# Per-head attention units in one unrolled stream, and a fourth row buffer in a routed-expert stage

## The edit

- The attention is unrolled on every engine as one stream of 64 units; a unit is two steps (the two key groups of one half of the head rows). The scores of both groups are issued interleaved, one unit ahead, also across pairs.
- `values` holds a 64-column slice of V still and moves the transposed probabilities (128 columns), so that its result is already the transposed output: `turn_o` and `o_sb` go. The two groups of a unit write to partitions 0 to 63 and 64 to 127 of the same bank. Normalization moves ahead of the transpose: a multiplication of the 128x320 probabilities per step.
- The logits come from `oT` and a folded weight (`wo` times the router weight), made once ahead of the attention by 16 transposes and 16 small matmuls; `turn_y` and the copy `yT` go. The query scale and its sign are folded into the norm weights, so that the separate `nmx` instruction of each step goes.
- The probabilities and their transposes have four buffers each in place of two; keys and values are gathered per sequence into a ring of four. The list entries of a pair are written five pairs later, and the index copies on GpSimd go.
- In the tile stage four buffers take the rows in place of three, and a fetch is issued three tiles ahead in place of two. The clearing of these buffers goes.

```diff
-        y_in = again("y_in", "kv_t00", (P, 3, 2 * T))
+        y_in = [again(f"y_in{r}", "kv_t00", (P, 2 * T), at=r * 2 * T * 4) for r in range(3)] + [again("y_in3", "wo", (P, 2 * T))]
...
+                for q in range(2, B):
+                    p, b = q // 2, q % 2
+                    if q >= KVB:
+                        pool.wait_ge(o_ps, q - KVB + 1)
                     pool.sem_inc(taken, 1)
-                    gather_cache(pool, u)
-                    pool.wait_ge(kv_gathered[u], use * GATHERS + 16 * 4)
+                    gather_cache(pool, q)
...
+                    pool.wait_ge(kv_gathered[q % KVB], q // KVB * GATHERS + 16 * 2)
...
-                    if i >= 3:
-                        pool.wait_ge(z_ready, i - 2)
+                    if i >= ROWS:
+                        pool.wait_ge(z_ready, i - ROWS + 1)
...
-                    fetch(first_tile)
-                    fetch(first_tile + 1)
+                    for i in range(first_tile, first_tile + ROWS - 1):
+                        fetch(i)
                     for i in range(first_tile, end):
-                        if i + 2 < end:
-                            fetch(i + 2)
+                        if i + ROWS - 1 < end:
+                            fetch(i + ROWS - 1)
                         give(i)
...
+                def score(n):
+
+                    p, b, gp = n // 4, n // 2 % 2, n % 2
+                    if b == 0:
+                        pe.wait_ge(qT_ready, p * 2 + gp + 1)
+                    pe.wait_ge(kT_ready, p * 4 + 2 * b + gp + 1)
+                    if n >= 1:
+                        pe.wait_ge(sm_ready, 2 * n)
+                    for i, (q, k) in enumerate(((qT_hi, kT_hi), (qT_hi, kT_lo), (qT_lo, kT_hi))):
+                        for g in range(2):
+                            rows = slice(g * HD, (g + 1) * HD)
+                            mm = pe.matmul(bk(g)[:, 0:KEYS], q[rows, gp, b, :, :].rearrange("p h t -> p (h t)"), k[rows, b, gp, :],
+                                           start=(i == 0), stop=(i == 2))
+                    mm.then_inc(score_ps, 1)
+
...
+                def values(s):
+
+                    p, b, gp, g = s // 8, s // 4 % 2, s // 2 % 2, s % 2
+                    pe.wait_ge(pT_ready, s + 1)
+                    if s % 8 == 0 and p >= 1:
+                        pe.wait_ge(oT_ready, p)
+                    v = (G + 2 * gp + g) * HD
+                    for c, rows in enumerate(KCH):
+                        mm = pe.matmul(bk(4)[g * HD:(g + 1) * HD, (2 * b + gp) * P:(2 * b + gp + 1) * P], kv_t[(2 * p + b) % KVB][0:rows, c, v:v + HD],
+                                       pT[0:rows, s % TURNED, c, :], start=(c == 0), stop=(c == NCH - 1))
+                    if s % 4 == 3:
+                        mm.then_inc(o_ps, 1)
+
+                def logits(p):
+
+                    pe.wait_ge(oT_ready, p + 1)
+                    for k in range(KT):
+                        mm = pe.matmul(bk(7)[:, 0:E], oT[:, k, :, :].rearrange("p b t -> p (b t)"), wr[:, k, :], start=(k == 0), stop=(k == KT - 1))
+                    mm.then_inc(lg_ps, 1)
...
+                for n in range(KT):
+                    for k in range(KT):
+                        mm = pe.transpose(bk(n)[:, k * P:(k + 1) * P], wo[:, k, n * P:(n + 1) * P], ident[:, :])
+                    mm.then_inc(woT_ps, 1)
+                turn_q(0)
+                pe.wait_ge(woT_ready, KT)
+                for k in range(KT):
+                    for n in range(KT):
+                        mm = pe.matmul(bk(4)[:, k * E:(k + 1) * E], woT[:, n, k * P:(k + 1) * P], route_w[:, n, :], start=(n == 0), stop=(n == KT - 1))
+                mm.then_inc(wr_ps, 1)
...
+                for n in range(UNITS):
+                    p, at, more = n // 4, n % 4, n // 4 + 1 < PAIRS
+                    if at == 2 and more:
+                        pe.wait_ge(kT_ready, p * 4 + 4)
+                        if p >= 1:
+                            pe.wait_ge(lg_read, p)
+                        turn_k(p + 1, 0)
+                    if at == 3 and more:
+                        pe.wait_ge(kT_ready, p * 4 + 6)
+                        turn_k(p + 1, 1)
+                    if n + 1 < UNITS:
+                        score(n + 1)
+                    if at == 2 and more:
+                        if p >= 1:
+                            pe.wait_ge(y_ready, p)
+                        turn_q(p + 1)
+                    turn_p(2 * n)
+                    turn_p(2 * n + 1)
+                    if n >= 1:
+                        values(2 * n - 2)
+                        values(2 * n - 1)
+                    if at == 1 and p >= 1:
+                        pe.wait_ge(kT_ready, p * 4 + 4)
+                        if p >= 2:
+                            places(p - 2)
+                        logits(p - 1)
+                        project_o(p - 1)
...
+                def masked(s):
+                    dve.wait_ge(score_ps, s // 2 + 1)
+                    if s >= PROBS:
+                        dve.wait_ge(pT_ps, s - PROBS + 1)
+                    dve.wait_ge(mask_step, s // 4 * 2 + 2)
+                    dve.sem_inc(gated_read, 1)
+                    dve.tensor_tensor_reduce(prob[:, s % PROBS, :], bk(s % 2)[:, 0:KEYS], mask[:, s // 4 % 2, :], 1.0, MASKED,
+                                             ALU.add, ALU.min, mx[:, s % 8:s % 8 + 1]).then_inc(sm_ready, 1)
+
+                def normalize(s):
+                    dve.wait_ge(prob_ready, s + 1)
+                    dve.reciprocal(rinv[:, s % 8:s % 8 + 1], rsum[:, s % 8:s % 8 + 1]).then_inc(rinv_step, 1)
+                    dve.wait_ge(rinv_step, s + 1)
+                    dve.tensor_scalar(prob[:, s % PROBS, :], prob[:, s % PROBS, :], rinv[:, s % 8:s % 8 + 1], None,
+                                      ALU.mult).then_inc(prob_scaled, 1)
```

More of the change, by code:

```diff
@@ L132, in bass_adaln_ffn_kernel @@
         route_w = place("route_w", (P, KT, E))
-        idx_c = [place(f"idx_c{u}", (P, 2 * NCH), I32) for u in range(2)]
-        idx_n = [place(f"idx_n{u}", (P, 2 * NCH), I32) for u in range(2)]
+        wr = place("wr", (P, KT, E))
         keep_at = sbuf_map[0]
@@ L308, in bass_adaln_ffn_kernel @@
         sbuf_map[0] = wT_at
-        kv_t = [[place(f"kv_t0{b}", (P, NCH, T)) for b in range(2)]]
+        kv_t = [place(f"kv_t0{b}", (P, NCH, T)) for b in range(2)]
         assert sbuf_map[0] <= xc_at
@@ L348, in bass_adaln_ffn_kernel @@
         sbuf_map[0] = stage_at + STAGES * PIECE * E * 4
-        kv_t.append([place(f"kv_t1{b}", (P, NCH, T)) for b in range(2)])
+        kv_t += [place(f"kv_t1{b}", (P, NCH, T)) for b in range(2)]
+        KVB = len(kv_t)
         qT_hi = place("qT_hi", (P, 2, 2, 2, C), F32R)
@@ L541, in bass_adaln_ffn_kernel @@
         taken = sem("taken")
-        idx_copied = sem("idx_copied")
-        kv_gathered = [sem(f"kv_gathered{u}") for u in range(2)]
+        kv_gathered = [sem(f"kv_gathered{u}") for u in range(KVB)]
         early_loaded = [sem(f"early_loaded{k}") for k in range(4)]
@@ L546, in bass_adaln_ffn_kernel, with gather_cache, gather_new @@
         early_ready = sem("early_ready")
[L548 to L568, removed]
+        def gather_cache(pool, q):
+            for c in range(2):
+                at = q * NCH + c
+                pool.indirect_dma_start(kv_t[q % KVB][:, c, :], None, kv_cache,
+                                        bass.IndirectOffsetOnAxis(own_cache[:, at:at + 1], 0),
+                                        bounds_check=POOL_ROWS - 1, oob_is_err=False).then_inc(kv_gathered[q % KVB], 16)
+        def gather_new(pool, q):
+            for c, rows in enumerate(KCH):
+                at = q * NCH + c
+                pool.indirect_dma_start(kv_t[q % KVB][0:rows, c, :], None, kv_dram,
+                                        bass.IndirectOffsetOnAxis(own_new[0:rows, at:at + 1], 0),
+                                        bounds_check=TOK - 1, oob_is_err=False).then_inc(kv_gathered[q % KVB], 16)
         with nc.Block() as block:
@@ L1396, in bass_adaln_ffn_kernel @@
         experts_ready = sem("experts_ready")
-        q_loaded = [sem(f"q_loaded{u}") for u in range(2)]
+        q_loaded = sem("q_loaded")
         y_stored = [sem(f"y_stored{u}") for u in range(2)]
@@ L1439, in bass_adaln_ffn_kernel @@
         tiles_ready = sem("tiles_ready")
-        y_in_zero = sem("y_in_zero")
         mine_loaded = [sem(f"mine_loaded{r}") for r in range(LISTS)]
-        rows_in = [sem(f"rows_in{r}") for r in range(3)]
+        rows_in = [sem(f"rows_in{r}") for r in range(ROWS)]
         zT_ps = sem("zT_ps")
@@ L1450, in bass_adaln_ffn_kernel @@
         K_BANKS = (5, 7)
[L1452 to L1460, removed]
+        UNITS = 4 * PAIRS
+        LATE = (KT - EARLY) * PIECES
         with nc.Block() as block:
@@ L1478, in store_y @@
[L1478 to L1486, removed]
@@ new lines, in store_y @@
+                def store_y(p):
+                    sp.wait_ge(y_ready, p + 1)
```

(142 more changed lines are left out.)

395 lines of the change are left out of this document (103 added, 292 removed).

## What the kernel has to compute

```python
q = _rope(_rms(q, q_norm_scale), pos); k = _rope(_rms(k, k_norm_scale), pos)
scores = jnp.einsum('bghtd,bgsd->bghts', qg, k_all) * SCALE       # 32 sequences, 8 heads, 4 key groups, 64 queries
scores = jnp.where(allowed[:, None, None, :, :], scores, -jnp.inf)  # window of 256 keys, head size 64
p = jax.nn.softmax(scores, axis=-1)
o = jnp.einsum('bghts,bgsd->bghtd', p, v_all).reshape(Bx, H, Tx, HD)
y = jnp.einsum('bto,do->btd', o, Wo)
logits = jnp.clip(xt @ gate_w.T, -50.0, 50.0)                     # xt is y; 8 experts, top 2
...
out = xt @ W.T + contrib.T       # W and the experts' sparse parts, weighted per token
```

## The kernel as it stood

| | |
|---|---|
| median of 3 runs | 1339.77 us (1337.54 to 1342.47) |
| the profiled execution | 1340.9 us, its span 1339.3 us |
| PE matmul busy | 1111.1 us (83%) in 4549 instructions |
| PE weight load busy | 812.0 us (61%) |
| VectorE (DVE) busy | 656.3 us (49%) |
| ScalarE (ACT) busy | 391.5 us (29%) |
| GpSimd (POOL) busy | 445.1 us (33%) |
| chain that ended last | PE 38%; DMA 7%; DVE 6%; issue 6%; ACT 5%; POOL 2% |
| granted TensorE clock, whole span | 0.781 of full speed |

### One profiled run, no edit

The page is one execution under the profiler, slowest core; times in us unless marked ns, Lnnn a source line. Parts: engine busy times, 40 slices in busy tenths (PEclk is TensorE's granted clock), DMA queues, the critical chain, the costliest instruction groups (busy, mean ns, idle before and its releaser), DMA issues.

```text
span 1339.3 us, 16836 instructions
## 1 busy us (share of the span) xinstructions
PE 1111.1 (83%) x4549; PEld 812.0 (61%) x4549; DVE 656.3 (49%) x1795; ACT 391.5 (29%) x960; POOL 445.1 (33%) x551
## 2 busy tenths in 40 slices
PE   5899999999999077899998999989995576757674
PEld 4786586685784055666666666666663454545453
DVE  5646985896987745444444443444444112212221
ACT  3323223223326255433334333343331000101000
POOL 4213354444004343333333333333311323332322
PEclk8699999999999556766667666676666778777777
DMA  9455402304105343222211211111100333112320
GB/s 243 142 203 187 174 3 74 89 2 107 48 1 174 113 127 95 56 56 55 55 52 58 55 55 51 59 55 55 47 9 8 108 103 108 62 59 88 120 88 23
DMA packets 66337, 109.36 MB, mean 82 GB/s; under 512 B 29811, under 2 KB 31107, under 8 KB 66158
## 3 DMA queue, kind: packets, MB, share of 16 engines
q0 software_dynamic: 30368, 54.88, 14.5%
q1 hardware_dynamic: 34974, 52.14, 12.2%
q10 hardware_dynamic: 944, 1.74, 0.5%
HBM read 97.40 MB, written 37.49 MB: 101 GB/s over the span
## 4 chain that ended last, share of the span: by engine, by line
PE 38%; DMA 7%; DVE 6%; issue 6%; ACT 5%; POOL 2%; DVEq 0%; POOLq 0%; SPq 0%; ACTq 0%
PE bank L1767 8%; PE bank L1643 7%; DMA y_in<-yx_dram,mine 7%; PE bank L1679 5%; PE bank L1693 5%; PE bank L1686 4%; PE bank L1619 4%; ACT prob L1824 2%; PE bank L1757 2%; PE bank L1636 1%; DVE z_sb L2071 1%; PE bank L1657 1%; ACT pT L1829 1%; DVE mask L1898 1%; POOL out_dram L1592 1%
## 5 line engine op out<-in xcount | busy, mean ns | idle before, releaser
L1981 DVE CUSTOM_DVE_ANT_0 prob<-bank,mask 128x320 f32<-128x320 f32 x128 | 62.8, 491 | 195.1 <-PE bank L1679 191.6
L1693 PE MATMUL bank<-kv_t,pT 128*128 128x64 f32 (+1 forms) x768 | 157.9, 339 | 0.0
L1693 PEld LDWEIGHTS bank<-kv_t,pT 128*128 128x128 f32 (+1 forms) x768 | 141.8, 249 | 15.1
L566 POOL DMA_INDIRECT kv_t<-kv_dram,idx_n x96 | 96.4, 1005 | 89.6 <-DMA kv_t<-in_kv_cache,idx_c 52.1
L1757 PE MATMUL bank<-ident,y_in 128*128 128x128 f32 x176 | 36.0, 340 | 99.6 <-DMA y_in<-yx_dram,mine 99.6
L739 PE MATMUL bank<-wqkv,x1T 128*128 128x512 f32 x256 | 112.1, 593 | 1.3 <-ACT x1T L845 1.3
L1875 ACT ACTIVATE zT_hi<-bank 128x512 fp32r<-128x512 f32 x44 | 26.3, 598 | 268.0 <-PE bank L1757 268.0
L1757 PEld LDWEIGHTS bank<-ident,y_in 128*128 128x128 f32 x176 | 26.3, 177 | 113.5 <-DMA y_in<-yx_dram,mine 96.3
L1686 PE MATMUL bank<-ident,prob 128*128 128x128 f32 (+1 forms) x384 | 83.5, 336 | 12.4 <-ACT prob L1824 8.4
L1643 PE MATMUL bank<-wo,oT 128*128 128x512 f32 x128 | 91.5, 880 | 0.7 <-ACT oT L1809 0.7
L1767 PE MATMUL bank<-experts_hi,zT_hi 128*128 x176 | 91.7, 521 | 0.0
(11 more groups left out here) (316 smaller groups left out, 2463.2 us busy)
## 6 DMA issues: line engine op xcount, KB each, us to landing
table_dram<-wexp POOLq DMA_DIRECT2D x16, 512.0 KB, 2.9
xr<-in_x SPq DMA_DIRECT2D x4, 1024.0 KB, 6.6
yx_dram<-x SPq DMA_DIRECT2D x16, 256.0 KB, 2.2
q_dram<-q_out SPq DMA_DIRECT2D x16, 256.0 KB, 2.1
kv_dram<-kv_out SPq DMA_DIRECT2D x16, 256.0 KB, 2.3
early_stage<-table_dram SPq DMA_DIRECT2D x8, 512.0 KB, 4.3
q_t<-q_dram SPq DMA_DIRECT2D x16, 256.0 KB, 2.7
stage<-table_dram SPq DMA_DIRECT2D x16, 256.0 KB, 3.1
```

The costliest lines, as they stand in the source:

```text
L566: pool.indirect_dma_start(kv_t[u][b][0:rows, c, :], None, kv_dram, bass.IndirectOffsetOnAxis(idx_n[u][0:rows, b * NCH + c:b * NCH + c + 1] ...
L1693: mm = pe.matmul(bk(4)[:, (b * G + g) * HD:(b * G + g + 1) * HD], pT[0:rows, s % 2, c, :], kv_t[u][b][0:rows, c, (G + g) * HD:(G + g + 1) ...
L1981: dve.tensor_tensor_reduce(prob[:, s % 2, :], bk(s % 2)[:, 0:KEYS], mask[:, s // 4, :], 1.0, MASKED, ALU.add, ALU.max, mx[:, s:s + 1]).the ...
```

## On the chip

The kernel now needs 7.7% less time.

The kernel after takes 1237.24 us (median of 8 runs, 1233.84 to 1239.51) against 1339.9 us for the kernel before in the same comparison (8 runs); the ratio is 0.9227, with an interval of 0.921 to 0.9244. I had forecast 1170 us and at best 1105, at worst 1230 us: the direction was right, the time is outside the range.

What follows compares the result with a forecast made beforehand. TensorE was taken to bound the attention and, after the change, to set the tiles' pace. 1340 - 110 (attention) + 5 (fold) - 60 (tiles) = 1175 us; predicted 1170 us, range 1105 to 1230 us.

Steps and rivals of the forecast that it cites:

- the step that failed: Attention: a pair was to go from 34.4 us to 26 to 27 us, winning about 110 us over sixteen pairs.
- product with V: Attention: 1.57 us a step was to become an estimated 1.1 us for six instructions, winning 2 to 6 us a pair.
- scores: Attention: two steps' scores side by side in all four units, not once a pair; three meetings won, about 3 us.
- turns of output and y: Attention: removing these turns, together with the stall before the key turn, was to win about 2 us a pair.
- the stall before the key turn: Attention: TensorE's stall there was to go; with the turns of output and y worth about 2 us a pair.
- bind in part: Attention: latency loop of exponentials, scaling, turn and copy inside a unit, expected to limit the gain partly; no size given.
- less if the two groups overlap: Product with V: six instructions take below 1.1 us if both key groups, on separate column halves, overlap.
- Tiles: right mechanism: Tile stage: three tiles share one loop instead of two; 6.4 us a tile becomes 4.5 to 5.5, winning about 60 us.
- The base of 34.4 us a pair: Attention before the change: the time of one pair, 851.24 - 816.86 us, from which the gain was counted.
- The fold ahead of the attention: Making the folded logit weight before the attention was to cost some 5 us.
- The slower rival: Attention: gathers or the ScalarE and VectorE loop starve TensorE; 36 us a pair, 1350 us in all; chance of slower 0.03.
- GpSimd's gathers: Attention: serial gathers per sequence, one of two possible causes of starving TensorE, with a pair at 36 us.

## Looking back

### Why the prediction was wrong on the time and right on the direction

**The measured outcome comes from the deeper fetch in the tile stage.** The kernel before with a fourth row buffer and the fetch three tiles ahead, and the old attention, takes 1231.94 us, ratio 0.9179; the full change takes 1237.24 us, ratio 0.9227; the new attention alone takes 1347.22 us, ratio 1.0028. I had forecast 110 us from the attention and 60 us from the tiles. It was about none and about 110. The direction was right because of the tiles alone, the part that I had priced low. Where the time went, from the traces: the tiles to the end 296.0 to 187.2 us; from the last product with V to the first turned tile 32.6 to 21.4 us; the attention stream, the fold of the logit weight included, 537.7 to 556.4 us.

**The attention: the step that failed.** The prediction took 34.4 us a pair to 26 or 27 us. Measured, the mean of twelve pairs went from 33.6 to 34.1 us. TensorE's time of a pair by kind of work, each instruction counted from its start to the start of the next (us):

| work | before | after | forecast of the difference |
|---|---|---|---|
| product with V | 8.7 | 10.4 | -2 to -6 |
| scores | 5.6 | 3.3 | -3 |
| turns of output and y | 1.5 | none | -2, with the stall before the key turn |
| turns of the probabilities | 3.8 | 5.2 | none |
| turns of keys and queries | 4.5 | 2.3 | none |
| projection | 5.6 | 6.3 | none |
| logits | 1.0 | 1.7 | none |
| expert places | 0.8 | 0.9 | none |
| idle | 2.0 | 4.0 | "bind in part", no price |

The product with V and the idle time took back what the scores and the dropped turns gave. The turns and the projection changed with the clock at which they happened to run, and these changes nearly cancel.

**The product with V** was mis-sized in three ways. First, a step was taken at 1.57 us, its time at half clock. In the same pair other steps ran at full clock in 0.8 to 0.9 us, and the mean of the eight was 1.09 us, as low as the 1.1 us that the prediction hoped for. Second, the 1.1 us came from a projection of 5.89 us, which ran in part at full clock: one of its instructions takes 0.85 us at half clock and 0.43 us at full. A quarter of 0.85 us, 0.21 us, is what an instruction with 128 moved columns costs at half clock between two of equal rows. Third, the steps between unequal blocks were left out: where the rows go from 128 to 64 or back the next instruction starts after 0.35 us and the one behind it after 0.27 us, and this happens four times a unit, 0.8 us in all. So a step took 1.66 us (3.32 us for two). Why a change of rows costs that was not tested. With the old sides put back, the rest left as it is and the output not turned, the kernel took 1219.35 us, 18 us less; of this the turn left out would take back most (0.9 us a pair before).

The prediction's "less if the two groups overlap" was decided by the order of issue. The change issues three blocks of one group and then three of the other, and they ran one after the other. With the same instructions alternating between the two 64-column halves they started in twos, within 0.01 us, a unit took 1.70 us at half and 1.0 us at full clock, and the kernel 1166.01 us, 71 us less than the full change and within the range that I had given. So the overlap that I had allowed for is there to be had, and the change did not get it. The Trainium skill, "TensorEngine Tiling (Array Packing)", Key Properties, says that different tiles can load and multiply in parallel; the alternating kernel agrees, and the change's order shows that it does not come by itself.

**Scores: the step itself held.** Two steps' scores, issued together, run side by side: six matmuls in 1.1 us at half clock (0.5 us at full) where one step's three took 1.10 us. They gave 2.4 us a pair of the 3 forecast, since some of the meetings that were won lie at full clock, where a step costs about half.

**Waits: seen, and not priced.** The prediction named a loop of exponential, scaling, turn and copy that would bind in part, and put no time on it; its own terms, 7.4 to 8.4 us a pair times 16, give 118 to 134 us where it wrote 110. Idle time went from 2.0 to 4.0 us a pair, all of it ahead of the turns of the probabilities. The longest of the new waits, 2.15 us, was not that loop. VectorE ran the twelve small steps that choose each token's two experts, 2.3 us in a row, ahead of the next pair's first normalization. With only these moved to a place where TensorE is in the projection, the kernel took 1183.01 us, 54 us less. A pair lost 4.2 us, and only 0.8 us of them were idle time; for the rest the same instructions ran faster, at a mean granted clock of 0.80 in place of 0.70. The clock, which had fallen to the lower level at the 2.15 us wait, now fell one unit later; the projection still ran at the lower level in most pairs (6.6 us). So moving one short wait was worth five times the idle time that went with it. With the scaling cut to 8 of 320 columns, which leaves the rest unnormalized, the kernel took 1206.79 us, 30 us less. What makes a given wait the one at which the clock falls these runs do not show.

**Tiles: right mechanism, half the size.** The prediction said that a loop of finish, fetch, turn and multiply would serve three tiles in place of two and that TensorE would then set the pace with 4.5 to 5.5 us a tile. The stage went from 283 us (1043 to 1326) to 174 us (1048 to 1222), 3.95 us a tile and 3.6 us in its steady part. The term that was mis-sized is TensorE's pace. Before, each round of two tiles mostly had a wait of 4.1 to 4.5 us for rows, the multiplication behind it ran at half clock for the most part in 4.8 to 5.1 us, and only the next one at full clock in 2.8 us. One such wait (start us, us, what, idle before it):

```profile
1085.46 1.11 PE L1757 MATMUL bank<-ident,y_in 128*128 128x128 f32 x4 [4.11 <-DMA y_in<-yx_dram,mine]
```

With the rows there in time the long wait is gone, the granted clock is 1.00 in most of the first half and 0.94 in the second, and nearly every multiplication takes 2.8 us. I could have read both durations in the trace of before; the prediction averaged over them. An idle time taken away has to be counted twice, as itself and as the slow work behind it. The Trainium skill, "TensorE: Matmul & The Clock Gate", Part 1, says that the throttled clock is the default and that activity releases it; the trace agrees, 0.78 before and 1.00 and 0.94 after.

**Smaller terms.** The base of 34.4 us a pair was one of the longer pairs; twelve have a mean of 33.6 us, which alone is 13 us in sixteen. The logits from the held output cost 1.69 us a pair at half clock, where they had fallen at full clock before with about 1.1 us. The fold ahead of the attention took 3.7 us of turns and 3.8 us of small matmuls, 8.8 us from the first of them to the first key turn, against 5 forecast. The first rounds of the tiles are slower than the later ones; list loads and three row fetches are under way at once there, which may be why. None of these was isolated.

**The slower rival** of the prediction, starved matmuls in the attention with 36 us a pair, came half true: 34.1 us a pair in place of 26 to 27. Its 1350 us does not follow from its own terms: 36 us a pair costs 26 us, and with 5 us for the fold and 60 us gained in the tiles that is 1311 us. GpSimd's gathers, which it also named, were not the reason: GpSimd waited for TensorE to free the ring (130.1 us in 300 us), not the other way round.

### What to carry to other kernels

When a small fetch latency is exposed once a round, price its removal twice: the wait, and the work behind it that runs at the lower clock (here 4.8 to 5.1 us where it takes 2.8 us). When you take a duration from a trace, look at the granted clock beside it, and divide only what ran at one level. Issue half-width products on separate column halves alternately: here two accumulation runs one behind the other gained nothing and the alternating ones took half the time. In a stream with several engines, try long chains of small steps where TensorE has its longest piece, not between two of its small ones: the place was worth 54 us here, and the moved work is 2.3 us a pair.

### What the runs showed that I had not expected

- The order of six fp32 products (twelve instructions) halves their time: 3.32 to 1.70 us at half clock, 1.88 to about 1.0 us at full clock. For the scores, which use separate row halves, three and three was enough: in the kernel before two steps in a row took 1.14 us together.
- A wait of 2.2 us moved out of the way gave back 4.2 us a pair (34.1 to 29.9 us, means of twelve), of which 0.8 us was idle time of TensorE; other waits took the place of most of it.
- A product between blocks of unequal rows costs more than one between equal ones: at half clock the next instruction started after 0.35 us in place of 0.21 us, at full clock after 0.20 us in place of 0.11 us.
- With the tiles at 3.6 us, the loads of the row lists (2 KB each) come near to binding. In the kernel before with four row buffers the chain of the first half runs through one after another, 3.3 to 4.0 us apart:

```profile
1062.55 3.53 DMA mine<-list_dram
1066.24 3.10 DMA mine<-list_dram
1069.51 3.88 DMA mine<-list_dram
1073.55 3.48 DMA mine<-list_dram
1077.19 3.37 DMA mine<-list_dram
```

  Their median from issue to landing was 1.7 us in the kernel before, 2.5 us in the kernel after and 2.8 us in this one.
